# Single-tile score units for query tiles 2 to 5 in an attention and FFN layer

## The diff under test

A query tile of the second pair of group 0 (tiles 2, 3) or the first pair of group 1 (tiles 4, 5) gets a score unit of its own as soon as it is in, for the keys that are then in; where both tiles of a pair, or all four of a group, are in at that point, the unit is of two or four tiles as before. `done` now holds every tile of a unit, not only its even ones.

```diff
                 halves = [(j, t, 2) for t in (t0, t0 + 2)
-                          if (j, t) not in done and t + 1 <= k - 2]
+                          if not {(j, t), (j, t + 1)} & done
+                          and t + 1 <= k - 2]
                 if len(halves) == 2:
                     halves = [(j, t0, 4)]
+
+                halves += [(j, t, 1) for t in (t0 + 2 - t0 // 2, t0 + 3 - t0 // 2)
+                           if (j, t) not in done and t <= k - 2
+                           and (j, t // 2 * 2, 2) not in halves
+                           and (j, t0, 4) not in halves]
                 for u in halves:
                     if quarters + u[2] <= room:
                         at[k].append(u)
                         quarters += u[2]
-                        done.update((j, t) for t in range(u[1], u[1] + u[2], 2))
+                        done.update((j, t) for t in range(u[1], u[1] + u[2]))
```

## The program it belongs to

```python
xn = layernorm(x)
logp = log_softmax(xn);  p = exp(logp)
kl = sum(p * logp)[:, :, None] - einsum('bid,bjd->bij', p, logp)
attn = softmax(-kl) @ xn
ffn = (silu(xn @ dequant(w_gate).T) * (xn @ dequant(w_up).T)) @ dequant(w_down).T
out = x + attn + ffn
```

## Where the time went without the edit

| | us |
|---|---|
| median of 3 runs | 754.05 (749.76 to 844.16) |
| the profiled execution's own time | 752.38 |
| its span, slowest core | 750.7 |
| spans of the eight cores | 747.0 to 750.7 |
| PE busy | 736.4 (98%) |
| PEld busy (weight loads, beside PE) | 366.2 (49%) |
| DVE busy | 244.2 (33%) |
| ACT busy | 124.6 (17%) |
| POOL busy | 29.0 (4%) |

### Profiler output for the unedited kernel

One profiled execution on the slowest core, in us unless ns is written; L12 is line 12 of the kernel. 1 busy time (PEld: TensorE's weight loads), 2 busy tenths in 40 slices (PEclk: granted clock), 3 DMA queues, 4 the chain that ended last, 5 costly groups with the idle time before them and its releaser, 6 DMA issues.

```text
span 750.7 us, 9303 instructions; the slowest of 8 cores (747.0 to 750.7 us)
## 1 busy us (share of the span) xinstructions
PE 736.4 (98%) x3713; PEld 366.2 (49%) x3772; DVE 244.2 (33%) x301; ACT 124.6 (17%) x204; POOL 29.0 (4%) x38
## 2 busy tenths in 40 slices
PE   7998999999999999999999999999999999999997
PEld 3653564664666544444444444444444444444443
DVE  6853020020022111551137211641147111731156
ACT  5866104103100111001110111001110111001100
POOL 2321000000000100000000000000000000000000
PEclk9999999999999999999999999999999999999999
DMA  9997000000510580621024300630042300000037
GB/s 237 248 171 133 1 1 1 1 1 0 92 23 1 89 136 1 103 37 29 1 37 76 58 1 0 113 57 1 0 65 48 56 1 1 0 1 1 1 153 295
DMA packets 33306, 42.58 MB, mean 57 GB/s; under 512 B 26352, under 2 KB 26608, under 8 KB 30960
## 3 DMA queue, kind: packets, MB, share of 16 engines
q0 software_dynamic: 2592, 18.88, 15.2%
q1 hardware_dynamic: 30240, 22.45, 12.5%
q10 hardware_dynamic: 432, 0.66, 0.2%
HBM read 46.17 MB, written 8.39 MB: 73 GB/s over the span
## 4 chain that ended last, share of the span: by engine, by line
PE 93%; DMA 3%; issue 1%; SPq 1%; DVE 1%; POOL 0%; ACT 0%; DVEq 0%; ACTq 0%; POOLq 0%
PE ps L393 22%; PE ps L407 22%; PE ps L443 22%; PE ps L344 12%; PE ps L370 5%; PE ps L366 5%; PE ps L368 5%; DMA pT_gu<-ptile 1%; SPq L271 1%; DMA x_sb<-x 1%; DMA xnT<-xntok 1%; POOL xntok L290 0%; PE ps L329 0%; PE ps L433 0%; DVE st_bn L564 0%
## 5 line engine op out<-in xcount | busy, mean ns | idle before, releaser
L393 PE MATMUL ps<-xnT,pT_gu 128*128 128x512 bf16 x753 | 172.3, 379 | 0.8
L407 PE MATMUL ps<-xnT,pT_gu 128*128 128x512 bf16 x752 | 172.3, 379 | 0.8
L443 PE MATMUL ps<-ex_hd 128*128 128x512 bf16 x745 | 164.2, 379 | 0.8
L643 DVE TENSOR_TENSOR ex_hd<-scr,ps 128x1024 bf16<-128x1024 f32 x48 | 58.6, 1222 | 279.8 <-ACT scr L545 279.8
L649 DVE SCALAR_TENSOR_TENSOR x_sb<-ps,x_sb 128x1024 f32<-128x1024 f32 x95 | 115.8, 1224 | 41.3 <-PE ps L443 41.3
L407 PEld LDWEIGHTS ps<-xnT,pT_gu 128*128 128x128 bf16 x768 | 75.2, 98 | 90.6
L393 PEld LDWEIGHTS ps<-xnT,pT_gu 128*128 128x128 bf16 x768 | 75.1, 98 | 90.5
L443 PEld LDWEIGHTS ps<-ex_hd 128*128 128x128 bf16 x760 | 74.4, 98 | 89.7
L545 ACT ACTIVATE scr<-ps 128x1024 f32<-128x1024 f32 x48 | 49.1, 1023 | 413.5 <-PE ps L407 413.4
L344 PE MATMUL ps<-pT_gu,xnT 128*128 128x512 bf16 (+1 forms) x572 | 113.1, 356 | 3.2 <-ACT ex_hd L512 2.1
L344 PEld LDWEIGHTS ps<-pT_gu,xnT 128*128 128x128 bf16 x584 | 56.9, 98 | 57.5 <-issue 6.1
(11 more groups left out here) (32 smaller groups left out, 126.7 us busy)
## 6 DMA issues: line engine op xcount, KB each, us to landing
o<-x_sb SPq DMA_DIRECT2D x15, 512.0 KB, 2.8
x_sb<-x SPq DMA_DIRECT2D x14, 512.0 KB, 5.6
pT_gu<-wg POOLq DMA_DIRECT2D x6, 1024.0 KB, 10.4
pT_gu<-wu POOLq DMA_DIRECT2D x6, 1024.0 KB, 16.0
ex_hd<-wd POOLq DMA_DIRECT2D x6, 1024.0 KB, 9.7
x_sb<-x SPq DMA_DIRECT2D x2, 256.0 KB, 4.7
x_sb<-x ACTq DMA_DIRECT2D x2, 256.0 KB, 5.0
xnT<-xntok SPq DMA_TRANSPOSE x16, 5.1
```

What stands on the lines that cost most here:

```text
L393: te.matmul(gate[:, q * 512:(q + 1) * 512], wg_sl(b, dc, hcb), xnT_sl(dc, th * 1024 + q * 512, 512), start=(dc == 0), stop=(dc == NDC - 1))
L407: ins = te.matmul(up[:, q * 512:(q + 1) * 512], wu_sl(b, dc, hcb), xnT_sl(dc, th * 1024 + q * 512, 512), start=(dc == 0), stop=(dc == NDC ...
L443: ins = te.matmul(out[:, q * 512:(q + 1) * 512], hact_sl(hcb, tt * 128, 128), wd_sl(b, hcb, q * 512, 512), start=(hcb == 0), stop=(hcb == ...
L643: v.tensor_tensor(out=hact_sl(hcb, th * 1024, 1024), in0=e32_sl(idx), in1=unit2((2 * idx + 1) % 4), op=ALU.mult).then_inc(s_hact, 1)
```

## Expected

The prediction took TensorE as the limit around the change. Idle time won (-0.4 us) and new waits (+0.8) summed to about +0.4 us on 754.05, so 754.5 us, between 750.0 and 758.5.

## Timing with the edit

The edit cost 0.6% of the run time.

| | before | after |
|---|---|---|
| median, 9 runs each | 750.01 us | 754.95 us |
| lowest | 749.76 us | 753.31 us |
| the profiled execution's own time | 752.38 us | 754.97 us |
| spans of the eight cores in it | 747.0 to 750.7 us | 749.0 to 753.3 us |
| PE busy, slowest core | 736.4 us | 741.0 us |

After over before is 1.006, with a 95% interval of 1.0049 to 1.0071: slower by 4.9 us, far less than 2%, but clear of noise. The profiled execution of the kernel before, 752.38 us, is one of its slower ones: its slowest core is the one with the wait of 2.13 us in the earlier trace rows.

A forecast was written before the change was run, and what follows sets the result against it.

The forecast's parts named there:

- TensorE's work stays the same: On TensorE, the limit around the change: the change adds and removes no column; eight pair units become sixteen single ones.
- a single eviction takes 358 ns: On ScalarE: a straight line through 683 ns for 512 columns and 466 for 256 gives 358 for 128.
- the 2.0 us that were held against the change: ScalarE's evictions in the ramp: two singles cost 0.25 us more than a pair, 2.0 us over eight.
- 0.4 us of idle time ahead of the dense stretch: Before TensorE's gapless matmuls: the 0.36 us wait for a transposed key tile can be won, -0.4 in the sum.
- both schedules hold the same work ahead of the last transpose: In the ramp: equal work ahead of the last transpose, so the ramp behind it hardly starts earlier; no separate size.
- VectorE's waits may spread: First half of the ramp, where VectorE waits 1.53 us for a transpose behind scores: the change may spread its waits.
- the size of the new waits: Steps 6 and 7 of the ramp: 0.5 to 1 us of new waits expected, +0.8 in the sum.
- four singles are 1.8 us of cover: Four score banks: four singles are 1.8 us of TensorE, four pairs 3.6, with one exponential of a tile between evictions.
- the one at 58 us: TensorE's 2.13 us wait before 60.29 us: part of the new 0.5 to 1 us of waits would lengthen it.
- The clock was expected to fall at 58 us: At TensorE's wait at 58 us, which part of the new waits lengthens, the clock also falls (0.79).
- The case of 770 us: Steps 5 to 8 each wait an exponential; 4 us slip plus longer low-clock stretch gives 770 us; over 2% slower: 0.02.
- The sum, +0.4 us: Whole kernel: -0.4 for idle time won and +0.8 for new waits, about +0.4 us, predicting 754.5 us.

## Looking back

### Why the size was wrong and the time was near

The main cause of the measured 4.9 us: TensorE came to wait on PSUM banks. In the dense part of the ramp it now stops twice for ScalarE to evict a score bank, for 1.14 to 1.29 us and for 2.05 us, on every core, and on some cores the clock steps down behind the longer stop. With two idle PSUM banks added to the four the changed kernel took 751.21 us, and with the sixth transpose also moved ahead of its step's scores 751.10, where the kernel before, taken beside them, took 750.10 and 750.82.

A single is a score unit of one query tile, a pair one of two, a quarter one query tile of a unit; step k is a turn of the ramp's loop, and the sixth transpose is that of query tile 5. The prediction was a forecast of +0.4 us on 754.05. Point by point:

- That TensorE's work stays the same held. Eight pairs became sixteen singles, and two singles take 1.06 us where a pair takes 1.04.
- That a single eviction takes 358 ns held (359 ns), but the 2.0 us that were held against the change for it do not show: with six banks and the sixth transpose moved, the waits are gone on seven of eight cores, all sixteen evictions are still in place, and the ratio to before is 1.0011 (0.9999 to 1.0023), with 60.0 against 59.8 us from the third transpose to the attention.
- That 0.4 us of idle time ahead of the dense stretch is won held: with only tiles 2 and 3 cut into singles, the time from the third transpose to the attention grew by 0.7 us with 1.14 to 1.29 us of new waiting in it, so about 0.5 us was won.
- That both schedules hold the same work ahead of the last transpose is true, and was the wrong thing to count. The sixth transpose stands behind 18 quarters instead of 12. VectorE waits 2.92 us for it in one piece, and the exponential of tile 7 comes late at the very time when only four short units stand ready. The prediction said that VectorE's waits may spread; they gathered.
- The step that failed is the size of the new waits: 0.5 to 1 us at steps 6 and 7 was forecast, 3.2 us at steps 5 and 7 was measured. The mechanism was named (four singles are 1.8 us of cover, with an exponential between their evictions), but the cover was not held against the length of what ScalarE does in between. The exponential alone takes 1.24 us; with the wait for its input (1.94 us) and the evictions beside it, the 1.8 us are spent.
- That these waits would lengthen the one at 58 us failed. Even before it stood on only two of the eight cores (2.13 and 0.48 us), and the prediction took one core for all. After the change it is on none; TensorE, held up in step 7, seems no longer to run into the later tiles; that is argued from the traces, not tested.
- The clock was expected to fall at 58 us. It fell behind the wait of 2.05 us instead, on two of eight cores in the profiled execution of the change and on five of eight with singles for tiles 4 and 5 alone (a mean granted clock of 0.79 to 0.82 in that stage of 8 us). The full clock is 2.4 GHz, and such a mean says that a part of the stage ran at 1.2 GHz. Such cores took 1.2 to 2.1 us longer to the attention than the others of the same execution, and the time is that of the slowest of eight. Together with the 3.0 us that the median core lost, this makes up about the 4.9. The lower clock was never taken away by itself, so its share is read from the traces and not shown by a run.
- The case of 770 us that was named as the strongest way to slower, steps 5 to 8 each waiting a whole exponential and the ramp slipping 4 us, does not add up: 754.05 and 4 are 758, and the other 12 us were put down to a longer stretch at the low clock without a row for them. Measured were 1.2 to 2.1 us on a core with the low clock.
- The sum, +0.4 us, is thus too small by a factor of twelve. That the predicted 754.5 us lies near the 754.95 measured is luck: it was added to 754.05 us, the median of three runs, and nine runs put the kernel before at 750.01.

The Trainium skill advises, in "Perfetto Trace Analysis", section "Matmul Optimizations", that all eight PSUM banks be used. This case agrees as far as it goes: two idle banks took away 3.8 of the 4.9 us once units were short, and changed nothing that shows (ratio 0.9993) in the kernel before, whose units are longer.

What stays open, beside the clock's share: with only the sixth transpose moved, on four banks, the kernel is 2.6 us slower than before. Of this 1.4 us, on late-starting cores 1.8, lie between the third transpose and the attention; the rest is not explained.

### What to carry to other kernels

Before units of work are cut smaller to start sooner, multiply the new unit's time by the number of buffers that it rotates through, and compare that with the longest thing which the evicting engine does between two evictions; here 4 x 0.45 us met an exponential of 1.24 us that had itself waited 1.94 us. In an in-order queue, count what each small but urgent instruction (here a transpose of 0.61 us that the whole ramp hangs on) stands behind at every step, not only at the last. And a forecast of a difference needs a base that is better known than the difference: here three runs gave 754.05 us and nine gave 750.01.

### What the runs showed of the hardware

After a wait of TensorE of 2.05 us in the midst of dense work its granted clock fell on some cores and not on others of the same execution, with the same instructions: with only tiles 4 and 5 cut into units of one tile, core 0 had 0.79 and core 6 1.00 in the stage from 32 to 40 us, after the same wait of 2.05 us. Behind the waits of 1.14 to 1.29 us no core showed it. In the kernel before, a wait of 2.13 us at 58 us on one core was followed by the same: 0.79 in the stage from 56 to 64 us. Such a mean lies between the two levels, 2.4 GHz (1.00) and 1.2 GHz.
